# Expert weight loads spread over the rounds, and half of the scatters put behind the state products

### What is the reference?

```python
x = layernorm(x + attention(x))      # mixing projections, a linear recurrence over time, gated output
logits = x @ router_w + expert_bias
top_vals, top_idx = top_k(logits, 2)
weights = softmax(top_vals)
for e in range(16):                  # each token needs only its two experts
    y_e = relu(x @ w1[e] + b1[e]) @ w2[e] + b2[e]
    routed += comb[:, e:e+1] * y_e
x = layernorm(x + shared_expert(x) + routed)
```

### Which lines change?

Three things are changed. `c_scatter(u, 1)`, the first scatter of a round that follows the long power operation on GpSimd, now also waits for `kv_ps(u + 3)`, the state products (L479) of the unit three ahead, for u up to 12. The first-layer weights of experts 12 to 15 are loaded one at a time in the SyncE rounds u = 2 to 5, and the second-layer weights of experts 0 and 1 in the rounds u = 14 and 15; before, all six were loaded after the last round. The remaining three first-layer loads (experts 0 to 2, 3 to 6, 7 to 11) are the same in size, but the first of them now also waits for `x1` of unit 14. The counts that the readers wait for are adapted: the same loads are waited for.

```diff
--- before.py
+++ after.py
@@ -243,6 +243,11 @@
                     before(sp, f"mixed{n}", u, 2)
                 sp.dma_start(hT[u % 2][:, :, 1:T + 1], hidden_t[:, u * UB:(u + 1) * UB, :]).then_inc(sem(f"h_in{u % 2}"), 16)
 
+            W1_FREE = -(-(2 * VD + 4 * UT) // (HIDDEN + HC))
+
+            def load_w1(e0, e1):
+                sp.dma_start(w1_sb[:, e0:e1, :], w1_dram[e0:e1, :, :].rearrange("e p n -> p e n")).then_inc(sem("w1_in"), 16)
+
             def load_res(u):
                 before(sp, "z", u)
                 sp.dma_start(h_res[:, :, :], hid_v[:, u, :, :]).then_inc(sem("h_res_in"), 16)
@@ -262,24 +267,24 @@
                 if u + 1 < UNITS:
                     load_h(u + 1)
                 sp.dma_start(w2_sb[:, u:u + 1, :, :], w2_dram[:, u:u + 1, :, :]).then_inc(sem("expert_weights"), 16)
+                if u >= UNITS - 2:
+                    sp.dma_start(w2_sb[:, u - UNITS + 2:u - UNITS + 3, :, :], w2_dram[:, u - UNITS + 2:u - UNITS + 3, :, :]).then_inc(sem("expert_weights"), 16)
+                elif u - 2 + W1_FREE < EXPERTS:
+                    load_w1(u - 2 + W1_FREE, u - 1 + W1_FREE)
                 load_res(u - 1)
                 write_pad(u - 2)
             load_res(UNITS - 1)
             write_pad(EXPERTS - 2)
             write_pad(EXPERTS - 1)
-            sp.dma_start(w2_sb[:, 0:2, :, :], w2_dram[:, 0:2, :, :]).then_inc(sem("expert_weights"), 16)
-
-            def load_w1(e0, e1):
-                sp.dma_start(w1_sb[:, e0:e1, :], w1_dram[e0:e1, :, :].rearrange("e p n -> p e n")).then_inc(sem("w1_in"), 16)
             at = lambda n: n // (HIDDEN + HC)
-            load_w1(-(-(2 * VD + 4 * UT) // (HIDDEN + HC)), EXPERTS)
+            done(sp, "x1", UNITS - 2)
             done(sp, "o_ps", UNITS - 2)
             done(sp, "kv_ps", UNITS - 2)
             load_w1(0, at(VD))
             done(sp, "o_ps", UNITS - 1)
             load_w1(at(VD), at(2 * VD))
             done(sp, "attn_ps", UNITS - 1)
-            load_w1(at(2 * VD), -(-(2 * VD + 4 * UT) // (HIDDEN + HC)))
+            load_w1(at(2 * VD), W1_FREE)
             sp.wait_ge(sem("padded"), (EXPERTS + 1) * 16)
             for p in range(2):
                 sp.wait_ge(sem(f"scattered{p}"), UNITS // 2 * TILES * TOPK * 16)
@@ -645,7 +650,7 @@
 
             keep_on(P1, 4)
             done(pe, "base_out", UNITS - 1)
-            pe.wait_ge(sem("expert_weights"), (UNITS - 1) * 16)
+            pe.wait_ge(sem("expert_weights"), UNITS * 16)
             pe.wait_ge(sem("b2_ready"), 1)
             pe.wait_ge(sem("tile_table"), 1)
             e_turn(0, 0)
@@ -1016,6 +1021,8 @@
             def c_scatter(u, j):
                 done(pool, "slots", u)
                 done(pool, "rows1", u)
+                if j == 1 and u + 3 < UNITS:
+                    done(pool, "kv_ps", u + 3)
                 pool.nop(nofuse=True)
                 for k in range(TOPK):
                     G.indirect_dma_start(rows_dram[:, :], bass.IndirectOffsetOnAxis(slot[u % 2][:, j, k:k + 1], 0),
@@ -1393,7 +1400,7 @@
                 if j + 2 < ETILES:
                     e_hid2(j + 2, i % 2, (i + 2) % W_RING)
 
-            dve.wait_ge(sem("w1_in"), 4 * 16)
+            dve.wait_ge(sem("w1_in"), (3 + EXPERTS + (2 * VD + 4 * UT) // -(HIDDEN + HC)) * 16)
             for j in range(2):
                 e_w1(j, j)
                 e_xT(j, j, 0)
```

### Where does the old version spend its time?

How to read it: one execution, slowest core, us unless ns; L and a number is a source line. 1 busy time by engine, 2 the same in 40 slices (tenths; PEclk the granted TensorE clock), 3 DMA queues, 4 the chain that set the end, 5 groups by cost and what they waited for, 6 DMA issues and landing times.

```text
span 820.6 us, 27821 instructions
## 1 busy us (share of the span) xinstructions
PE 774.2 (94%) x8906; PEld 590.8 (72%) x8907; DVE 538.9 (66%) x1714; ACT 478.5 (58%) x1250; POOL 540.9 (66%) x678
## 2 busy tenths in 40 slices
PE   9999999999999999999977679999999999999994
PEld 6566666665666665665654459999999999999741
DVE  3457788879888888889864515555555555555266
ACT  3445766667666766667644306665665566656356
POOL 5555688888888888888886623555455555455454
PEclk9999999999999999999998879999999999999998
DMA  5001102221122202221016313222222222221194
GB/s 179 14 29 44 44 25 63 62 70 42 44 61 67 64 28 62 60 71 47 26 34 221 105 53 83 80 64 66 65 65 65 64 68 62 63 70 39 36 403 185
DMA packets 48271, 61.40 MB, mean 75 GB/s; under 512 B 8594, under 2 KB 33432, under 8 KB 48048
## 3 DMA queue, kind: packets, MB, share of 16 engines
q1 hardware_dynamic: 39200, 42.83, 17.4%
q0 software_dynamic: 8704, 17.06, 6.2%
q10 hardware_dynamic: 272, 0.26, 0.1%
HBM read 37.73 MB, written 23.43 MB: 75 GB/s over the span
## 4 chain that ended last, share of the span: by engine, by line
PE 79%; DVE 7%; issue 6%; POOL 3%; DMA 2%; ACT 2%; SPq 1%; DVEq 0%; POOLq 0%; ACTq 0%
PE psB L630 16%; PE psO L642 16%; PE psO L566 6%; PE psP L342 6%; PE psO L559 5%; PE psP L333 3%; PE psB L501 3%; PE psB L459 3%; POOL dispatched_rows L1021 2%; PE psO L347 2%; PE psP L429 2%; PE psP L423 2%; PE psP L619 2%; PE psB L491 2%; PE psB L479 2%
## 5 line engine op out<-in xcount | busy, mean ns | idle before, releaser
L1044 POOL DMA_INDIRECT expert_results<-yw_all,row_tail x144 | 147.4, 1024 | 149.2 <-ACT yw_all L914 124.9
L904 ACT ACTIVATE hide<-psB,w_ring 128x128 f32<-128x128 f32 x432 | 126.3, 365 | 90.2 <-DVE hide L1375 62.3
L1021 POOL DMA_INDIRECT dispatched_rows<-rows,slot x128 | 130.3, 1018 | 35.2 <-issue 27.4
L630 PE MATMUL psB<-x1T,w_ring 128*128 128x128 f32 x1152 | 143.8, 278 | 3.0 <-issue 2.3
L642 PE MATMUL psO<-w_sb,hide 128*128 x1152 | 142.5, 277 | 0.2 <-issue 0.2
L630 PEld LDWEIGHTS psB<-x1T,w_ring 128*128 128x128 f32 x1152 | 135.6, 193 | 5.9 <-issue 4.9
L642 PEld LDWEIGHTS psO<-w_sb,hide 128*128 128x128 f32 x1152 | 134.2, 192 | 0.4 <-issue 0.3
L1001 POOL TENSOR_TENSOR w_ring<-w_ring,tot 128x128 f32<-128x128 f32 (+2 forms) x160 | 117.9, 758 | 0.0
L1365 DVE COPY w_ring<-w_sb 128x516 f32 x144 | 56.6, 434 | 81.2 <-issue 80.3
L1096 DVE SCALAR_TENSOR_TENSOR psP<-psP,cols,delta 128x512 f32<-128x512 f32 x80 | 57.3, 753 | 59.8 <-PE psP L342 59.8
L559 PE MATMUL psO<-x1T,mats 128*128 128x512 f32 x128 | 74.0, 661 | 2.6 <-ACT hide L863 2.6
(11 more groups left out here) (204 smaller groups left out, 1382.5 us busy)
## 6 DMA issues: line engine op xcount, KB each, us to landing
rows<-dispatched_rows SPq DMA_DIRECT2D x144, 66.0 KB
w_sb<-expert_results SPq DMA_DIRECT2D x5, 1024.0 KB, 10.6
h_res<-in_hidden SPq DMA_DIRECT2D x16, 256.0 KB, 3.1
out<-w_sb SPq DMA_DIRECT2D x16, 256.0 KB, 3.3
hT<-in_hidden_t SPq DMA_DIRECT2D x15, 256.0 KB, 3.9
w_sb<-in_w SPq DMA_DIRECT2D x14, 256.0 KB, 3.8
expert_results<-yw_all,row_tail POOLq DMA_INDIRECT x144
w_sb<-in_w SPq DMA_DIRECT2D x2, 1032.0 KB, 10.5
```

The source lines that it names most:

```text
L630: last = mm(up_ps(p)[:, c // 2, at:at + PART], w1b[w][s][:, c * 128:(c + 1) * 128], xTe[p][:, s * PART:(s + 1) * PART], start=True, stop=True)
L904: last = A(hide[p][:, c, s * PART:(s + 1) * PART], psB[:, 2 * p + c // 2, at:at + PART], ACT.Relu, bias=w1b[w][s][:, HIDDEN + c:HIDDEN + c ...
L1021: G.indirect_dma_start(rows_dram[:, :], bass.IndirectOffsetOnAxis(slot[u % 2][:, j, k:k + 1], 0), rows[k][u % 2][:, j, :], None).then_inc( ...
L1044: G.indirect_dma_start(back_dram[:, :], bass.IndirectOffsetOnAxis(row_tail[:, i, s, 1:2].bitcast(u32), 0), yw[i][:, s, :], None, bounds_ch ...
```

### How fast was the old version?

| what | value |
|---|---|
| time, median of 3 | 822.36 us |
| the profiled execution's own time, and its span | 822.42 us, 820.6 us |
| TensorE busy, share of the span | 774.2 us, 94% |
| GpSimd busy, share of the span | 540.9 us, 66% |
| length of one round (start of L342 at 347.78, 374.11, 400.43 us) | 26.3 us |
| granted TensorE clock, 400 to 410, 410 to 420, 420 to 440 us | 1.00, 0.83, 1.00 |
| granted TensorE clock, 440 to 450, 450 to 460 us | 0.69, 0.79 |
| DMA engines' busy share, 376 to 400, 430 to 440, 440 to 450 us | 0.16, 0.51, 0.90 |
| last 16 scatter instructions on GpSimd (units 14 and 15) | 457.65 to 479.0 us |
| first `e_up` of the expert stage (L630) | 487.87 us |

### Did it help?

Run time went up by 1.9%.

The changed kernel takes 837.79 us (median of 8 runs), the kernel before 822.33 us in the same comparison: a ratio of 1.0188, 95% interval 1.0168 to 1.0208. It is 15.5 us slower; the forecast was 819.8 us in a range of 816.8 to 823.2.

A forecast was written before the change was run, and what follows sets the result against it. TensorE was taken to pace the rounds and a serial chain their end; -1.9 us (unit 14's rows), -1.0 (clock) and +0.3 (later scatters) sum to -2.6 us, or 819.8 us, range 816.8 to 823.2.

The forecast's parts named there:

- some 0.2 us behind the end of the state products: GpSimd's scatters in a round: start moves from 402.30 to about 0.2 us behind the products' end at 402.49, 0.4 us later.
- let TensorE set the pace of the rounds: In the rounds of the first stage TensorE was taken as the bound; at their end a serial chain.
- the slack of the loop: GpSimd's last-level product ended at 396.46, TensorE took it at 396.96: 0.5 us of slack, so the shift just fits.
- 0.3 us in all: Cost of the new wait on GpSimd's scatters over all rounds together: 0.3 us added to the time.
- the price named for the other side: Rounds: slack smaller than it looks, 0.3 us lost in each of 13, 3.9 against 1.9 won, 824.4 us; slower: chance 0.12.
- 1.9 us at unit 14's rows: End of the rounds: unit 12's last scatter lands 2.1 us sooner, of which TensorE can use 1.9 us.
- 1 us by a better clock: From 440 to 450 us the clock was 0.69; shorter idle time may keep it up, estimated gain 1 us.
- the 2.4 that were assumed: Landing of unit 12's last scatter should fall from 4.48 to about 2.4 us, the median scatter's time.
- 2.9 had been forecast: End of the rounds: TensorE's gain of 1.9 us at unit 14's rows and 1.0 us by the clock, together.
- four more weight loads in the early rounds cost nothing: Loads moved into the rounds find DMA engines that are 0.16 busy, and cost nothing.
- the danger lay in GpSimd's slack: Strongest way to a slower result: GpSimd's 0.5 us slack in the rounds is smaller than it looks; slower: chance 0.12.

### Why was the prediction wrong?

**The main cause.** Of the rounds of the first stage eleven grew from 26.3 to 27.5 us and a twelfth by 0.5 us, 13.8 of the 16.0 us by which the profiled span grew, because GpSimd, which stands in the loop that paces a round, was made to wait for TensorE's state products before it issues its scatters. With this wait alone added to the kernel before, the time was 840.03 us against 822.9 and the round 27.51 us; with everything of the change but this wait it was 822.59 us against 822.46 and the round 26.3 us; with the same wait on a signal that comes before GpSimd is free, 822.27 us. So neither the loads nor the wait as an instruction cost it, but the lateness of the signal.

**The delay was mis-sized by a factor of three.** The prediction put GpSimd's scatters some 0.2 us behind the end of the state products and so 0.4 us later than before. In a middle round of the changed kernel they started 0.92 us behind that end (387.32 to 388.24), 1.11 us later against the power operation ahead of them; with one scatter instruction that took 1.45 us where one of 1.30 had been, the next product step on GpSimd came 1.27 us later. The 0.2 us is what the profile shows between a product on TensorE and a product on GpSimd that waits for it; for an indirect DMA that waits it doesn't hold here.

**The slack was not there.** This is the step that turned the sign. The prediction let TensorE set the pace of the rounds, and took 0.5 us between the end of one GpSimd product (396.46) and TensorE's use of it (396.96) for the slack of the loop. It is the slack of one of several places. At another, TensorE was waiting already in the kernel before; rows of GpSimd, VectorE and TensorE:

```profile
386.67 1.97 POOL L1001 TENSOR_TENSOR w_ring<-w_ring,tot 128x256 f32<-128x256 f32 x2
387.51 1.16 DVE L1189 TENSOR_SCALAR z_std<-moments 128x4 f32<-128x4 f32 x1
389.36 0.46 PE L459 MATMUL psB<-w_ring,K 64*32 64x64 f32 x32 [0.45 <-DVE pair L1120]
```

GpSimd makes the factors of the recurrence in steps, and TensorE multiplies with them level by level; the rows are step 1 and the second level. VectorE's z_std, which adds a constant to 4 elements in a partition, ran from 387.51 to 388.67 in the kernel before, and GpSimd's products of step 1 ended at 388.64: it isn't an operation of 1.15 us, but one of 0.17 (its shortest time in the same trace) that was held until GpSimd was done. The pair product and TensorE's second level stand behind it, and TensorE's 0.45 us of idle time there says that the slack was nothing. A delay of 0.35 us put ahead of GpSimd's step 0, the first product step behind the delayed scatters, without any wait, made the round 0.31 us longer; the wait's 1.27 us made it 1.20 us longer. So 0.3 us in all was forecast where eleven rounds cost 1.2 us each, and the price named for the other side, 0.3 us for a round and 824.4 us, had the right place and a quarter of the size.

**Which path hands it on is only partly settled.** The trace of the changed kernel has two VectorE operations that grew, place_of (the product of chosen and place) from 1.25 to 2.52 us and z_std from 1.15 to 1.69 (medians), and no others of weight. Moving place_of to a time when GpSimd computes nothing took it to 0.29 us, but the next operation took 2.20 us instead and the round stayed at 27.54 us, so that run decides nothing on place_of. With z_std on ScalarE the round fell by 0.15 us only, to 27.36, and TensorE waited 0.81 us straight for GpSimd's products: with z_std off VectorE most of the loss stays. How it divides between GpSimd's lateness and the operations it holds on VectorE stays open, since others grew in z_std's place (delta from 0.68 to 1.78 us). The Trainium skill, page "SBUF — State Buffer", section "Who interferes with whom", says that VectorE and GpSimd share a pair of SBUF ports as an exclusive lock, that a VectorE operation with two SBUF inputs contends with a GpSimd one that reads SBUF, and that scalar forms in their two-port mode do so too. The traces agree for GpSimd's products: place_of has two SBUF inputs, z_std and the addition that was held in place_of's stead are scalar forms (whether in the two-port mode no run here shows), and each ended 0.03 to 0.16 us behind the last of GpSimd's products, while VectorE's operations that read PSUM kept their times (0.68 us for z). They don't show such a hold beside GpSimd's power operation: chosen, with two SBUF inputs, took 0.29 us in the middle of its 2.93 us.

**The loads gave what was named, and it was lost at the next unit.** The prediction had TensorE win 1.9 us at unit 14's rows and 1 us by a better clock. With the loads alone the wait at those rows fell from 1.90 to 1.01 us, so half of it came: the last scatter of unit 12 landed in 3.60 us, not in the 2.4 that were assumed. The clock gave more than was put on it: the granted clock was 1.00 from 440 to 460 us, where it had been 0.69 and 0.79, and TensorE's work from unit 14's rows to the end of the shared expert behind them took 15.68 us instead of 18.00. TensorE was 3.2 us ahead there, counted from the last state products, where 2.9 had been forecast. In the kernel before, the end of that work and unit 15's rows were:

```profile
455.74 3.84 PE L566 MATMUL psO<-mats,hide 128*128 128x128 f32 x32 [0.86 <-ACT hide L863]
459.46 0.66 PE L519 MATMUL psO<-mats,rows 128*128 128x128 f32 x4
```

Not seen was what came next. With the loads alone TensorE waited 4.12 us for unit 15's rows, where before it hadn't waited, because unit 13's last scatter landed in 7.03 us instead of 2.3. The transfer beside it is the last weight load (1290 KB), which in both kernels waits for TensorE's attention output of unit 15. TensorE got there sooner, so the load went out 0.85 us ahead of that scatter, and no longer 1.26 us behind it. It doesn't take moved loads for that: in the profile of the kernel before with nothing added but the wait on the earlier signal, there is no wait at unit 14's rows, the same load stands 0.07 us behind that scatter, the landing took 5.8 us and TensorE waited 1.36 us for unit 15's rows. The loads alone came out at a ratio of 1.0002 (0.9987 to 1.0017), no measurable difference.

**What was right.** That four more weight loads in the early rounds cost nothing (the rounds of the kernel with the loads alone are 26.3 us long), that TensorE gains some 3 us in the early half of the tail, and that the danger lay in GpSimd's slack.

### What carries over to other kernels?

Before a wait is put on an engine, walk the whole loop that it stands in, from its next output round to its next input, and take the smallest slack of all users; an operation whose duration is far above the shortest time of the same form (1.15 us beside 0.17) is a hidden wait, and there the slack can be zero. A wait is free only if its signal comes before the engine is free. A load that waits for an engine goes out sooner when that engine gets faster: look at which transfer then stands beside it, and what waits for that one.

### What did the runs show of the hardware?

- A VectorE operation can be held through several GpSimd products in a row, not only one: in the changed kernel place_of, listed from 393.57, ended at 396.10, behind three GpSimd product groups that ran without a gap from 393.61 to 395.94. The same operation's shortest time in that trace is 0.27 us. Beside GpSimd's power operation (384.00 to 386.93) a VectorE product of the same size with two SBUF inputs took 0.29 us and wasn't held.
- An indirect DMA on GpSimd that had to wait for TensorE began 0.92 us behind the end of the matmuls as the profile models it; GpSimd products that waited for TensorE began 0.2 us behind. What makes up the difference stays open.
- Scatter instructions of GpSimd aren't all alike: of the eight in a round, one took 1.30 us and the others 0.95 to 1.06. In the changed kernel it was one of 1.45 us, from 389.61 to 391.06, and VectorE's transpose of w_sb ran until 391.07. This wasn't tested by itself.
- How long unit 13's last scatter took to land went with when the weight load of 1290 KB was issued: 7.1 and 7.0 us with the load 0.62 and 0.85 us ahead, 5.8 us with the load 0.07 us behind, 2.3 us with the load 1.26 us behind. Those are four profiles; the order of the two was not changed by itself. In the kernel before, unit 13's first two scatters, at 437.97 and 439.31 behind the weight loads issued from 436.31 on, took 6.4 and 6.0 us as well, but nothing waited for them.
